# A second attention layer on row and column groups of TensorE, without stacking moves, with the copies of VectorE between its masks

**Profiler page.** One profiled execution on the slowest core, in us unless ns is written; L12 is line 12 of the kernel. 1 busy time (PEld: TensorE's weight loads), 2 busy tenths in 40 slices (PEclk: granted clock), 3 DMA queues, 4 the chain that ended last, 5 costly groups with the idle time before them and its releaser, 6 DMA issues.

```text
span 561.7 us, 9589 instructions; the slowest of 8 cores (552.7 to 561.7 us)
## 1 busy us (share of the span) xinstructions
PE 523.1 (93%) x3184; PEld 459.6 (82%) x3184; DVE 433.4 (77%) x1067; ACT 287.6 (51%) x740; POOL 286.6 (51%) x468
## 2 busy tenths in 40 slices
PE   4788699999999999999999999989998999999994
PEld 2576588888888888888888888878987899999972
DVE  3567879878888888888888888869787566676675
ACT  4344753664655655655655655611322476677310
POOL 0579894943943952952921921987558403350010
PEclk9788889999999999999999999998999999999998
DMA  7581322330220320320310220231323435532001
GB/s 155 168 234 54 104 72 75 95 93 2 96 93 1 95 88 8 94 82 14 93 59 1 83 68 1 78 114 54 95 76 94 99 90 161 141 90 62 2 0 39
DMA packets 19633, 43.83 MB, mean 78 GB/s; under 512 B 3328, under 2 KB 8064, under 8 KB 19456
## 3 DMA queue, kind: packets, MB, share of 16 engines
q1 hardware_dynamic: 19584, 43.21, 26.5%
HBM read 36.38 MB, written 0.52 MB: 66 GB/s over the span
## 4 chain that ended last, share of the span: by engine, by line
PE 47%; DVE 34%; ACT 6%; issue 6%; SPq 3%; DMA 3%; DVEq 1%; ACTq 0%
PE bank L460 11%; PE bank L462 11%; PE bank L461 11%; DVE probs L1332 5%; DVE probs L1352 5%; PE bank L841 5%; DVE work L1311 3%; PE bank L598 3%; PE bank L822 3%; DVE work L1309 3%; SPq L319 3%; DVE work L1310 3%; DVE xn L1385 2%; DVE pT_hl L1288 2%; ACT probs L1058 2%
## 5 line engine op out<-in xcount | busy, mean ns | idle before, releaser
L395 POOL CAST wq_h<-stage 128x256 fp32r<-128x256 f32 x88 | 40.9, 465 | 112.9 <-PE bank L462 102.6
L1018 ACT ACTIVATE work<-bank 64x512 f32<-64x512 f32 (+1 forms) x112 | 66.4, 593 | 45.9 <-PE bank L822 23.4
L397 POOL TENSOR_TENSOR wo_l<-stage,wo_h 128x256 fp32r<-128x256 f32 x96 | 75.8, 790 | 7.7
L460 PE MATMUL bank<-xT_h,wq_h 128*128 128x512 f32 (+1 forms) x200 | 73.6, 368 | 5.3 <-DVE wq_l L1288 3.1
L397 POOL TENSOR_TENSOR wq_l<-stage,wq_h 128x256 fp32r<-128x256 f32 x88 | 69.9, 794 | 7.0
L461 PE MATMUL bank<-xT_l,wq_h 128*128 128x512 f32 (+1 forms) x200 | 71.8, 359 | 0.0
L462 PE MATMUL bank<-xT_h,wq_l 128*128 128x512 f32 (+1 forms) x200 | 71.8, 359 | 0.0
L1058 ACT ACTIVATE probs<-probs,negmax 128x256 f32<-128x256 f32 (+1 forms) x128 | 60.4, 476 | 11.9 <-DVE negmax L1332 10.7
L460 PE MATMUL bank<-wo_h,aT_h 128*128 128x512 f32 x152 | 61.4, 404 | 1.7 <-DVE aT_l L1288 1.7
L462 PE MATMUL bank<-wo_h,aT_l 128*128 128x512 f32 x152 | 59.4, 391 | 0.0
L395 POOL CAST wo_h<-stage 128x256 fp32r<-128x256 f32 x96 | 43.8, 456 | 30.6 <-issue 29.4
(11 more groups left out here) (146 smaller groups left out, 1420.2 us busy)
## 6 DMA issues: line engine op xcount, KB each, us to landing
stage<-in_w_q SPq DMA_DIRECT2D x16, 512.0 KB, 3.8
stage<-in_w_o SPq DMA_DIRECT2D x16, 512.0 KB, 3.7
stage<-in_w_kv SPq DMA_DIRECT2D x16, 256.0 KB, 2.9
stage<-in_w_down SPq DMA_DIRECT2D x4, 512.0 KB, 4.1
q_hl<-pT_hl SPq DMA_DIRECT2D x24, 64.0 KB, 2.0
probs<-in_xT SPq DMA_DIRECT2D x4, 256.0 KB, 7.1
xn<-in_x SPq DMA_DIRECT2D x1, 1024.0 KB, 10.2
stage<-in_w_up0a SPq DMA_DIRECT2D x2, 512.0 KB, 3.8
```

The costliest lines, as they stand in the source:

```text
L395: nc.gpsimd.tensor_copy(w_h[key][:, piece], raw).then_inc(s_high, 1)
L397: last = nc.gpsimd.tensor_tensor(w_l[key][:, piece], raw, word(w_h[key][:, piece]), ALU.subtract)
L460: nc.tensor.matmul(out_ap, ah, bh, start=first, stop=False, skip_group_check=skip)
L1018: return nc.scalar.activation(dst, src, ACT.Copy)
```

**Timings so far.**

| what | value |
|---|---|
| time, median of 2 runs | 570.7 us (563.92 and 577.49) |
| profiled execution, its own time | 563.48 us |
| span of its slowest core | 561.7 us (8 cores: 552.7 to 561.7) |
| TensorE busy, matmul | 523.1 us, 93% |
| VectorE, ScalarE, GpSimd busy | 77%, 51%, 51% |
| chain that ended last | PE 47%, DVE 34%, ACT 6%, issue 6% |
| first transpose of layer 1's units | about 445.7 us |
| last value matmul of its units | about 531.3 us |
| copy of one transposed unit | ScalarE 592 ns, VectorE 686 ns |
| a projection matmul of 512 columns, start to start | 0.23 us |

**Reference program.**

```python
B, S, _ = hidden_states.shape
H, D = (NUM_HEADS, HEAD_DIM)
qkv = hidden_states @ w_attn + b_attn
q, k, v = jnp.split(qkv, 3, axis=-1)
...
scores = jnp.einsum('bqhd,bkhd->bhqk', q, k) * SCALE
slopes = jnp.asarray(_alibi_slopes(H))
...
scores = jnp.where(causal[None, None], scores + bias[None], -jnp.inf)
attn = jax.nn.softmax(scores, axis=-1)
out = jnp.einsum('bhqk,bkhd->bqhd', attn, v).reshape(B, S, HIDDEN)
return out @ w_proj + b_proj
...
x = _layernorm(x + _L0_attn_ref(...), axis=-1)
x = _layernorm(x + _L0_ffn_ref(...), axis=-1)
x = _layernorm(x + _L1_attn_ref(...), axis=-1)
x = _layernorm(x + _L1_ffn_ref(...), axis=-1)
```

**Modification.** Keys of all four groups of 128 head dimensions (a chunk) are projected before the first scores, and the queries of all chunks before the first transposes. The stacking moves are gone: high and low parts stay where ScalarE and VectorE write them, and each score is three matmuls on the 32 rows of its pair of heads, accumulated in a bank; the matmuls of two units (a duo) are issued alternately, in different row groups. Score banks are four instead of three, the rings of probabilities and of transposed probabilities have six slots. The value product is turned: the values of a pair, padded with 16 columns of zeros, are the stationary side, 32 columns wide, the transposed probabilities move, and the four pairs of a chunk (a quad of units) write four column groups of one bank, already transposed. Reciprocals of the row sums are spread to rows, transposed on TensorE and multiplied in. VectorE's copy of a transposed unit now stands between the two masks of a duo. The residual and layernorm of the first token tile stand behind the loop on VectorE.

```diff
-        k1 = ((aT_h[:, 0:2, OWN:SEQ], aT_l[:, 0:2, OWN:SEQ]),
-              tuple(pT_all[:, a:a + SEQ].rearrange("p (a k) -> p a k", a=2) for a in (2048, 2048 + SEQ)))
-        q1_h, q1_l = aT_h[:, 2:4, OWN:SEQ], aT_l[:, 2:4, OWN:SEQ]
-        k_stack = tuple(b[:, :, :, :].rearrange("p l b k -> p (l b) k") for b in (k_hl, q_hl))
-        q_stack = (v_hl[:, :, :, :, :].rearrange("p b l (e t) d -> p (b l) e (t d)", e=2),
-                   pT_all[:, 0:2048].rearrange("p (r e q) -> p r e q", r=PAIRS, e=2))
+
+
+        k1_h, k1_l = (b[:, :, :, :].rearrange("p l b k -> p (l b) k") for b in (k_hl, q_hl))
+        q1_h = v_hl[:, :, :, :, :].rearrange("p l b (e t) d -> p (l b) e (t d)", e=2)
+        q1_l = (aT_h, aT_l)
...
         def heads_of(u):
 
-            if u >= LAST_UNIT + PAIRS:
-                return [(LAST_HEAD + u - LAST_UNIT - PAIRS, 1, slice(0, YK))]
-            if u >= LAST_UNIT:
-                return [(LAST_HEAD + 2 * (u - LAST_UNIT) + e, 0, slice(e * XK, (e + 1) * XK)) for e in range(2)]
-            H, j = 2 * (u // 3), u % 3
-            if j == 1:
+            quad, r = divmod(u, 4)
+            c, kind = divmod(quad, 3)
+            H = c * HPC + 2 * r
+            if kind == 0:
                 return [(H + e, 0, slice(e * XK, (e + 1) * XK)) for e in range(2)]
-            return [(H + j // 2, 1, slice(0, YK))]
+            return [(H + kind - 1, 1, slice(0, YK))]
+
+        def outs_of(c):
+
+            return (slice(0, OWN),) if c < CH - 1 else (slice(0, P), slice(P, OWN))
+
+        def quad_of(c, i):
+
+            return 3 * c + (2 if c < CH - 1 or i == 1 else 0)
+
+        def out_no(c, i):
+
+            return c + i
...
-            def stack(c):
-
-                def move(dst, src, r):
-
-                    for i, part in enumerate(src):
-                        to, rows = slice(PR * i, PR * (i + 1)), slice(PR * r, PR * (r + 1))
-                        sp.dma_start(word(dst[to, r]), word(part[rows, :, :])).then_inc(s1_stack[c % 2][r], 16)
-
-                k_h1, k_l1 = k1[c % 2]
-                sp.wait_ge(s1_k, c + 1)
-
-                after(sp, s1_s, CU * (c - 1))
-                keys = k_stack[c % 2].rearrange("p r (a k) -> p r a k", a=2)
-
-                ahead = 1 if c < 2 else PAIRS
-                for r in range(ahead):
-                    move(keys, (k_h1, k_l1, k_h1), r)
-                sp.wait_ge(s1_q, 2 * c + 2)
-                for r in range(PAIRS):
-                    move(q_stack[c % 2], (q1_h, q1_h, q1_l), r)
-                    if r + ahead < PAIRS:
-                        move(keys, (k_h1, k_l1, k_h1), r + ahead)
...
-            def l1_scores(u):
-
-                c = u // CU
-                r = heads_of(u)[0][0] % HPC // 2
-                if u % 3 == 0 or LAST_UNIT <= u < LAST_UNIT + PAIRS:
-                    pe.wait_ge(s1_stack[c % 2][r], 96 * (c // 2 + 1))
-                if u == 0:
-
-                    pe.wait_ge(s1_v, 1)
-
-                after(pe, s1_masked, u - 2)
-                for H, which, cols in heads_of(u):
-                    last = nc.tensor.matmul(SC[u % 3][:, cols],
-                                            q_stack[c % 2][0:3 * PR, r, H % 2, which * P:(which + 1) * P],
-                                            k_stack[c % 2][0:3 * PR, r, 0:YK if which else XK], start=True, stop=True)
-                last.then_inc(s1_s, 1)
+            def l1_queries(c):
+                if c == 0:
+                    weights_ready("query1")
+
+                if c >= 2:
+                    pe.wait_ge(s1_v, c + 1)
+                project(Q_BANK1[c][:, 0:OWN].rearrange("p (y a s) -> p y a s", y=2, a=2), "query1", 512, c * P,
+                        own_tokens).then_inc(s1_qproj, 1)
+
+            def l1_scores(d):
+
+                c = d // 6
+
+                pe.wait_ge(s1_k, 3 if d == 0 else CH)
+                pe.wait_ge(s1_q, 2 * c + 2)
+
+                after(pe, s1_masked, 2 * d - 2)
+                pieces = len(heads_of(2 * d))
+                for i in range(pieces):
+                    for term in range(3):
+                        for u in (2 * d, 2 * d + 1):
+                            H, which, cols = heads_of(u)[i]
+                            rows, own = slice(u % 4 * PR, (u % 4 + 1) * PR), slice(which * P, (which + 1) * P)
+                            low_q = q1_l[H % 2][rows, c, OWN + own.start:OWN + own.stop]
+                            last = nc.tensor.matmul(
+                                SC[u % 4][:, cols], low_q if term == 2 else q1_h[rows, c, H % 2, own],
+                                (k1_l if term == 1 else k1_h)[rows, c, 0:YK if which else XK],
+                                start=term == 0, stop=term == 2)
+                last.then_inc(s1_s, 2)
...
             def l1_transposes(u):
 
                 pe.wait_ge(s1_exp, u + 1)
 
                 after(pe, s1_pT[u % 2], u // 2)
-                if u == 1:
-                    pe.wait_ge(s1_qraw, 2)
+                if u < 2:
+                    pe.wait_ge(s1_qraw, u + 1)
                 for j in range(4):
-                    last = nc.tensor.transpose(T[u % 2][:, j * P:(j + 1) * P], probs1[:, u % RING, j * P:(j + 1) * P],
-                                               ident_t[:, :])
+                    last = nc.tensor.transpose(T[u % 2][:, j * P:(j + 1) * P],
+                                               probs_ring[u % RING][:, j * P:(j + 1) * P], ident_t[:, :])
                 last.then_inc(s1_t, 1)
 
-            def l1_pv(u):
-
-
-                pe.wait_ge(s1_pT[u % 2], u // 2 + 1)
-                if u == 0:
+            def l1_pv(n):
+
+                c, kind = divmod(n, 3)
+                for i in range(2):
+                    pe.wait_ge(s1_pT[i], 2 * n + 2)
+                if n == 0:
                     pe.wait_ge(s1_v, TT)
-                g = u // GU if u < LAST_UNIT else GROUPS1 - 2 + (u >= LAST_UNIT + PAIRS)
-                if g == 0 or u == group_end(g - 1):
-
-                    after(pe, s1_nat, g - 1)
-                for H, which, cols in heads_of(u):
-                    to = (which * GR + H % GR if u < LAST_UNIT else H % HPC) * PV
-                    keys = 4 if which else 2
-                    for j in range(keys):
-                        at = cols.start + j * P
-                        last = nc.tensor.matmul(O[g % 2][:, to:to + PV], pT1[:, u % 3, at:at + P],
-                                                v1[:, j, H * D1:H * D1 + PV], start=j == 0, stop=j == keys - 1)
+                    pe.wait_ge(s1_zero, 1)
+                if kind == 0:
+                    if c < 2:
+                        pe.wait_ge(s1_qraw, c + 3)
+                    else:
+                        pe.wait_ge(s1_out, c - 1)
+                if c == CH - 1 and kind == 1:
+                    pe.wait_ge(s1_out, CH)
+                out_ap = O[c % 2]
+                blocks = [(e, j) for e in range(2) for j in range(2)] if kind == 0 else [(kind - 1, j) for j in range(4)]
+                own = slice(0, P) if kind == 0 else slice(P, OWN)
+                for e, j in blocks:
+                    for r in range(PAIRS):
+                        at = (e * 2 + j if kind == 0 else j) * P
+                        v = (c * PAIRS + r) * 3 * D1 + e * D1
+                        last = nc.tensor.matmul(out_ap[r * PR:(r + 1) * PR, own], v_pad[:, j, v:v + PR],
+                                                pT_ring[(4 * n + r) % RING][:, at:at + P],
+                                                start=kind == e == j == 0, stop=(kind != 1) and (e, j) == blocks[-1],
+                                                skip_group_check=True)
                 last.then_inc(s1_pv, 1)
 
-            def l1_out_transposes(c):
-
-                pe.wait_ge(s1_nat, 2 * c + 2)
-
-                pe.wait_ge(s1_qraw, min(c + 3, CH))
-                for i in range(2):
-                    last = nc.tensor.transpose(PJ[:, OWN + i * P:OWN + (i + 1) * P], nat[:, i, c * P:(c + 1) * P],
-                                               ident_t[:, :])
-                last.then_inc(s1_natT, 1)
-
-            def l1_last_out_transposes(i):
-
-                pe.wait_ge(s1_nat, GROUPS1 - 1 + i)
-                if i == 0:
-
-                    pe.wait_ge(s1_aT, CH - 1)
-                else:
-
-                    pe.wait_ge(s1_pT[1], UNITS // 2)
-                nc.tensor.transpose(LAST_OUT_BANK[i][:, 0:P], nat[:, i, (CH - 1) * P:CH * P], ident_t[:, :]) \
-                    .then_inc(s1_natT, 1)
+            def l1_recip_transposes(c, i):
+
+                pe.wait_ge(s1_rows, out_no(c, i) + 1)
+                for t in range(2) if c < CH - 1 else (i,):
+                    last = nc.tensor.transpose(O[c % 2][:, OWN + t * P:OWN + (t + 1) * P],
+                                               recip_rows[:, t, :, :].rearrange("p h d -> p (h d)"), ident_t[:, :])
+                last.then_inc(s1_rowsT, 1)
...
             l1_values(0)
             l1_values(1)
```

(301 more changed lines are left out.)

111 lines of the change are left out of this document (26 added, 85 removed).

**After the run.** Change in run time: -1.7%.

| | before | after |
|---|---|---|
| time, median, both measured on one chip | 562.64 us | 552.5 us |
| ratio | | 0.9827, 95% interval 0.9805 to 0.9849 |
| span of the slowest core, profiled execution | 561.7 us | 550.6 us |
| first transpose of the units to last value matmul, on the slowest core of each | 88.1 us | 64.3 us |

The kernel became 10.1 us faster, 1.7%, clear of the noise. In most executions of experiments 1 to 4 some cores ran at a lower granted clock (0.81 to 0.94) and took longer, so those experiments are read on the cores whose clock was 0.97 or more ("the cores read").

What follows compares the result with a forecast made beforehand. TensorE was taken to bound the second attention layer. 563.5 us less 13 us for earlier-ending units plus 3 us of tail gave 553 us, full column-group overlap 543 us; predicted 551 us, between the two, range 539 to 564 us.

Steps and rivals of the forecast that it cites:

- full overlap of the column groups: Value product: all four 32-column groups running at once would give a kernel of 543 us, bounded by ScalarE's 53 us.
- TensorE bounds the layer: Second attention layer: TensorE repeats a unit every 1.51 us without gaps; ScalarE has 53 us and VectorE 50 us.
- A pass pair overlaps only the next one, 16 steps, 0.43 us a unit: Value product: 32 passes a quad in 16 steps of about 0.11 us, 0.43 us a unit instead of 0.84.
- Two units side by side, 0.35 us of scores a unit: Scores: a duo in different row groups costs three times 0.23 us, 0.35 us a unit, where it was 0.23.
- Some 0.1 us a unit for changes of array shape: TensorE's units: switching between matmul shapes adds some 0.1 us to a unit of about 1.33 us.
- Forty-eight units, 64 us in all: Second attention layer: units of about 1.33 us each take 64 us in all, where they were 73 us.
- The first transpose moves from 445.7 to about 452 us: Start of the units: remaining keys and queries projected ahead delay the first transpose from 445.7 to about 452 us.
- the 518 us of the forecast: End of the units in the second attention layer: near 518 us instead of 531 us.
- the 13 us I had summed: Units of the second attention layer: the 13 us taken off 563.5 us, their end moving from 531 to near 518 us.
- The stacking moves go, but TensorE hardly waited for them: Scores' stacking moves: removing them gains little, as TensorE hardly waited for them; no size given.
- The tail gives back some 3 us: Tail: residual and layernorm of the first token tile, formerly under the last units, come behind them and cost some 3 us.

Runs made afterwards that it cites:

- experiments 1 to 4: Changed kernel with value loops swapped (582.21 us), scores issued unit by unit (552.16 us), softmax halved (549.95 and 550.85 us), copy behind masks (547.4 to 551.1 us).

**Why the prediction came out, and where its steps missed.**

The forecast was 551 us, and 552.5 us was measured against 562.64 us before, ratio 0.9827. Direction and size held, partly by luck, because misses cancelled: the forecast itself said that full overlap of the column groups would give 543 us; the overlap was full, and costs that it had left out or set too low took the difference. Its likeliest class missed too: it gave 0.68 to a gain of over 2% and 0.22 to a change within 2%, and the gain was 1.7%.

**The main cause.** The second attention layer was, and is, bound by TensorE, and what the change made cheap is the product of probabilities and values. Before, its eight passes cost 0.84 us a unit, 40 us over 48 units. After, 32 passes write four column groups of 32 outputs that run at once, and a product for four units takes 1.01 us, 12 us in all. The proof is the run in which all four pairs wrote one column group, with the same instructions and shapes: a product took 3.62 us, and the kernel 580.58 us, 28.1 us more than the changed kernel and 3.2% more than the one before. So turning the product with 32 columns is by itself no gain (3.62 us for four units against 3.36); the concurrency of the groups is all of it, and it pays for what the change costs elsewhere: scores and transposes now take 0.96 us a unit instead of 0.68. A unit fell from 1.51 to 1.21 us, 14.4 us over 48 units. The stretch from the first transpose of the units to the last value matmul fell by 23.8 us, from 88.1 to 64.3; another 8.4 us of that are key and query projections that were only moved ahead of it.

**"TensorE bounds the layer": right.** Before, TensorE was busy for 84.9 of 86 us in that stretch. After, it is busy for 59.9 of 64 us and waits 3.8 us for ScalarE. With the masks and exponentials on half of the columns, 9.8 us less for VectorE and 7.4 us less for ScalarE, only 3.3 us of the stretch went. The 53 us of ScalarE are a bound that the kernel didn't reach, as TensorE's own work is 60 us.

**"A pass pair overlaps only the next one, 16 steps, 0.43 us a unit": wrong.** I expected the two passes of one matmul, which use the same columns, to hold up the groups issued behind it. Four passes start together and 32 take eight steps of 0.11 us, 1.01 us with the change of shape, 0.25 us a unit. This term was too high by 0.18 us a unit, 8.6 us.

**"Two units side by side, 0.35 us of scores a unit": right.** The starts come in pairs, and the step from one pair to the next inside a duo is 0.23 us.

**"Some 0.1 us a unit for changes of array shape": too small.** The steps inside a kind of matmul are 0.11 us for a transpose, 0.23 us for a score pair and 0.11 us for a set of four value passes, which makes 0.44 + 0.35 + 0.22 = 1.01 us a unit. The unit takes 0.51 + 0.45 + 0.25 = 1.21 us. The other 0.2 us stand where one kind follows another; the kernel before, whose matmuls use 96 or 128 rows and all columns, shows none (4 x 0.11 + 0.23 + 8 x 0.11 = 1.55 us by steps, 1.51 us measured). Its unit was also split wrongly, 0.45 us of transposes and 0.23 us of scores, where the starts are 0.36 and 0.32 us apart; the sum is the same.

**"Forty-eight units, 64 us in all": the number right, by luck.** The measured sum is 48 times 1.21 us, 58 us, plus 3.8 us of waits on ScalarE and 4.0 us of output projection and reciprocal transposes, neither of which the forecast had, less 2.7 us of scores that were issued ahead: 63 us, against 64.3 us measured.

**"The first transpose moves from 445.7 to about 452 us": mis-sized.** 445.7 us was not the first transpose, which started at 443.2 us on that core. (And 452 plus 64 is 516, not the 518 us of the forecast; nothing stands for the 2 us.) Measured from the first value addition, the first transpose came 14.0 us later before and 25.1 us later after: 11.1 us, not 6. The work is the two last key and the two last query projections, 8.4 us at the prices of the kernel before (24 matmuls of 512 columns at 0.23 us and 24 of 256 columns at 0.12 us); three duos of scores at 0.9 us, where three units at 0.23 us stood, 2.0 us; and a wait of 1.15 us for the low part of the queries; less 1.4 us that fill an earlier gap. That is 10.2 of the 11.1 us. As the same projections left the stretch, most of this is moved, not added; but the end of the units came 12.7 us earlier from that landmark, which is close to the 13 us I had summed.

**"The stacking moves go, but TensorE hardly waited for them": right.** With half of the moves left out, the kernel before took 562.54 us, ratio 0.9991 (0.9972 to 1.0011), though DMA issues of such moves stood for some 16 us, from 491.5 to 507.1 us, in its chain of work.

**"The tail gives back some 3 us": right in kind, 1.7 us in size.** From the last value matmul to the end of the slowest core it is 32.1 us instead of 30.4 us. The residual and layernorm of the first token tile now stand behind the last units, and TensorE waits for them. The timeline of the kernel after:

```profile
517.59 0.69 DVE L1551 TENSOR_TENSOR xn<-bank,xn 128x512 f32<-128x512 f32 x1
...
521.97 0.55 DVE L1454 TENSOR_SCALAR xn<-xn,meanvar,newton 128x512 f32<-128x512 f32 x1
522.57 0.42 PEld L859 LDWEIGHTS bank<-ident_t,xn 128*128 128x128 f32 x4 [1.91 <-DVE xn L1454]
```

**The copy between the masks** got no term in the sum, and needed none: with VectorE's copy of a transposed unit behind both masks the stretch took 63.8 to 65.3 us, core by core, around the 64.3 us of the changed kernel.

**What to carry to other kernels.**

Where TensorE is the bound and a matmul has 32 columns or 32 rows, ask how many of its neighbours use other groups: a product whose 32 passes took 3.62 us in one column group took 1.01 us in four. Test such an overlap by putting all of it into one group, not by changing the order of issue, which left the time of the scores unchanged and showed only about half of the cost in the value product (2.39 us). Price the places where one shape of matmul follows another, too: here they took 0.2 us of a 1.21 us unit. A chain of work full of DMA issues is no evidence of cost: leaving out half of the moves left the kernel's time unchanged, because TensorE was busy almost throughout.

**What the runs showed of the hardware that was not expected.**

Matmuls of different groups do not start in the order in which the program issues them. With three score terms of one row group issued ahead of three of the other, the starts still paired one of each group, at 484.54, 484.87 and 485.10 us, and the stretch from the first transpose to the last value matmul kept its 64.3 us. With eight value passes of each column group issued in a row, a product took 2.39 us, and the first pass of the third group started at 482.21 us, ahead of the last three passes of the second at 482.31, 482.42 and 482.53 us. Starts in strict order would have let only the last pass of a group run beside the first of the next: 29 steps of 0.11 us, 3.2 us, by estimate. So there is a reach to this, long enough for three matmuls of a group and not for all eight passes; what sets it was not measured. The profile shows when a matmul started and not in which order it reached the engine; that order is taken from the program. The Trainium skill, on the page "TensorE: Matmul & The Clock Gate", says in Part 3 on packing small matmuls that matmuls start and end strictly in program order, and in Part 2 that only weight loads are pulled ahead; the starts in these two runs do not agree, and the measurement decides.

Four column groups gave a factor of 3.6 (3.62 to 1.01 us). Part 3 of the same page of the Trainium skill gives 2.38 for three column groups with 512 moving columns; here there were four, with 128.

A change of array shape has a price in these rows. In the kernel after, the last value passes of a product start at 471.07 us and the reciprocal transposes behind them at 471.28 us, 0.21 us where steps before were 0.11 us; scores behind transposes take 0.22 us to their second step (479.11 to 479.33 us) and then 0.12 us. Each run of matmuls of one shape is 0.13 to 0.2 us longer than its inner steps make it (value product 1.01 us for eight steps of 0.11; eight transposes 1.03 us for 0.88; scores of a duo 0.89 us for 0.69). The Trainium skill's page "TensorEngine Tiling (Array Packing)", under Key Properties, says that a change of mode drains the engine; the longer steps at each change agree with it, though no run here shows that a drain is what makes them longer.
